# Low halves of the attention probabilities: one short tile on VectorE, twelve tiles on GpSimd in six operations

## What was changed

VectorE forms the low half of tile 12 alone, at step 1 of the next pair (after the last pair, behind all steps). GpSimd forms those of tiles 0 to 11 in six operations of two tiles. The places of the key operations follow the new ends of GpSimd's operations.

```diff
-LO_D = (2, 11)
-LO_P = ((0, 1), (3, 4), (5, 6), (7, 8), (9, 10), (12,))
+LO_D = (12,)
+LO_P = ((0, 1), (2, 3), (4, 5), (6, 7), (8, 9), (10, 11))
 LO_OP = {t: i for i, ts in enumerate(LO_P) for t in ts}
...
-KEY_SLOTS = {(0, 8): 0, (0, 12): 1, (1, 6): 2, (1, 12): 3, (2, 8): 4,
-             (2, 12): 5, (3, 4): 6, (3, 12): 7, (4, 4): 8, (4, 12): 9}
+KEY_SLOTS = {(0, 7): 0, (0, 11): 1, (1, 5): 2, (1, 11): 3, (2, 7): 4,
+             (2, 11): 5, (3, 3): 6, (3, 11): 7, (4, 3): 8, (4, 11): 9}
...
-                        if t and t - 1 in LO_D:
-                            low_probs(g, t - 1)
+                        if t == 1 and started:
+                            low_probs(g - 1, KT - 1)
...
             batches(batch)
             g = B * NP - 1
+            low_probs(g, KT - 1)
             normalise(NP - 1, g)
```

## What the kernel has to compute

```python
scores = jnp.einsum('bhsr,bhlr->bhsl', q_r, k_r)
attn = jax.nn.softmax(scores, axis=-1)
ctx_c = jnp.einsum('bhsl,bld->bhsd', attn, kv_rope)
```

## Where the time went without the edit

| what | value |
|---|---|
| median of 3 runs | 1059.85 us (1059.14 to 1061.44) |
| profiled execution: own time / span | 1060.04 us / 1058.2 us |
| mean granted TensorE clock | 0.955 of full speed |
| TensorE matmul (PE) busy | 978.0 us, 92% |
| VectorE (DVE) busy | 899.4 us, 85% |
| ScalarE (ACT) busy | 665.1 us, 63% |
| GpSimd (POOL) busy | 806.2 us, 76% |

### One profiled run, no edit

The page is one execution under the profiler, slowest core; times in us unless marked ns, Lnnn a source line. Parts: engine busy times, 40 slices in busy tenths (PEclk is TensorE's granted clock), DMA queues, the critical chain, the costliest instruction groups (busy, mean ns, idle before and its releaser), DMA issues.

```text
span 1058.2 us, 33892 instructions
## 1 busy us (share of the span) xinstructions
PE 978.0 (92%) x14398; PEld 622.0 (59%) x14398; DVE 899.4 (85%) x1168; ACT 665.1 (63%) x1259; POOL 806.2 (76%) x534
## 2 busy tenths in 40 slices
PE   5679999999999999999999999999999999998461
PEld 3435666666666666666666666666666666666340
DVE  7579899798979889898979897998989897888558
ACT  2546776576657766576657665776657665766323
POOL 0349988797888978897879788897889786877713
PEclk9979999999999999999999999999999999999555
DMA  9321111011111111011101111111111130100002
GB/s 338 125 59 27 38 33 42 22 37 28 43 24 27 32 33 42 20 37 33 42 22 37 27 42 26 27 32 33 43 19 37 33 107 22 27 20 12 1 1 80
DMA packets 78100, 45.81 MB, mean 43 GB/s; under 512 B 42423, under 2 KB 74486, under 8 KB 77502
## 3 DMA queue, kind: packets, MB, share of 16 engines
q1 hardware_dynamic: 67262, 37.10, 13.5%
q10 hardware_dynamic: 10688, 6.56, 2.2%
HBM read 17.27 MB, written 2.10 MB: 18 GB/s over the span
## 4 chain that ended last, share of the span: by engine, by line
PE 82%; DVE 8%; DMA 3%; ACT 2%; issue 2%; ACTq 1%; SPq 1%; DVEq 0%
PE ps_s L845 16%; PE ps_s L846 15%; PE ps_o L760 9%; PE ps_m L702 9%; PE ps_o L763 9%; PE ps_o L770 9%; PE ps_x L690 4%; PE ps_x L787 3%; DVE mx L1041 1%; DMA plo_all<-wkr_t_dram 1%; PE ps_x L723 1%; PE ps_x L816 1%; ACT big L537 1%; ACTq L496 1%; DVE xnt L1148 1%
## 5 line engine op out<-in xcount | busy, mean ns | idle before, releaser
L229 POOL TENSOR_TENSOR plo_all<-big 128x1024 f16<-128x1024 f32 x320 | 614.7, 1935 | 171.1 <-ACT big L537 169.0
L537 ACT ACTIVATE big<-ps_s 128x512 f32<-128x512 f32 x768 | 450.5, 596 | 258.7 <-PE ps_s L846 223.1
L1041 DVE TENSOR_REDUCE mx<-ps_m 128x2 f32<-128x1024 f32 x384 | 451.8, 1215 | 61.7 <-PE ps_m L702 58.7
L845 PE MATMUL ps_s<-qq,k_hl 128*128 128x512 f16 (+1 forms) x832 | 317.0, 381 | 4.6 <-ACT big L537 4.2
L846 PE MATMUL ps_s<-qq,k_hx 128*128 128x512 f16 (+1 forms) x832 | 316.1, 380 | 0.0
L760 PEld LDWEIGHTS ps_o<-k,big 128*128 128x128 bf16 x3072 | 180.9, 98 | 131.1 <-issue 23.3
L770 PE MATMUL ps_o<-k,plo_all 128*128 128x65 f16 x3072 | 218.3, 193 | 1.6 <-DVE plo_all L229 0.8
L760 PE MATMUL ps_o<-k,big 128*128 128x65 f16 x3072 | 219.0, 193 | 0.2 <-DVE ctx_m L1070 0.2
L763 PE MATMUL ps_o<-k,big 128*128 128x64 f16 x3072 | 219.1, 193 | 0.0
L229 DVE TENSOR_TENSOR plo_all<-big 128x512 f16<-128x512 f32 x128 | 160.4, 1253 | 0.8 <-ACT big L537 0.8
L770 PEld LDWEIGHTS ps_o<-k,plo_all 128*128 128x128 f16 x3072 | 144.6, 97 | 1.8 <-DVE plo_all L229 0.9
(11 more groups left out here) (186 smaller groups left out, 915.6 us busy)
## 6 DMA issues: line engine op xcount, KB each, us to landing
qq<-q_hi SPq DMA_DIRECT2D x128, 32.0 KB, 1.9
qq<-q_hi ACTq DMA_DIRECT2D x128, 32.0 KB, 1.9
qq<-q_lo SPq DMA_DIRECT2D x128, 32.0 KB, 1.9
tables<-kv_dram SPq DMA_DIRECT2D x8, 384.0 KB
xs<-x_dram SPq DMA_DIRECT2D x4, 512.0 KB, 12.9
big<-wq_dram SPq DMA_DIRECT2D x1, 2048.0 KB, 14.6
big<-wo_t_dram SPq DMA_DIRECT2D x1, 2048.0 KB, 18.3
tables<-d_w_dram SPq DMA_DIRECT2D x2, 1024.0 KB, 6.5
```

Source lines behind the costliest of these rows:

```text
L229: eng.tensor_tensor(lo[0:r, c], p[0:r, c], hi[0:r, :], ALU.subtract).then_inc(done, 1)
L537: act.activation(probs(t)[0:r, :], ps_s[0:r, (p * KT + t) % 2, :], ACT.Exp, scale=1.0 / SC).then_inc(p_done, 1)
L845: pe.matmul(ps_s[0:r, j % 2, :], k_hl[par][:, c], qq[p % 4][:, 0, :], start=True, stop=False)
L1041: dve.tensor_reduce(mx[:, u_:v_ + 1:v_ - u_], ps_m[:, i:i + 2, :], AX.X, ALU.max).then_inc(mx_read, 1)
```

## A guess before measuring

The prediction took TensorE to bound the kernel where the change acts. From 1059.85 us it subtracted 1 us of TensorE's gaps, given back by a lighter VectorE, for 1058.9 us, with a range of 1055.5 to 1062.

## Timing with the edit

Slower: a run takes 0.93% more time than it did.

The kernel after the change takes 1070.01 us (median of 3 runs, 1068.53 to 1070.81), against 1059.85 us before: a ratio of 1.0093, with a 95% interval of 1.0078 to 1.0108. It is slower by about 10 us. The profiled execution has a span of 1068.0 us.

What follows compares the result with a forecast made beforehand.

Steps and rivals of the forecast that it cites:

- TensorE bounds the kernel, so only its gaps can grow or shrink: From 100 to 900 us TensorE is busy 99.3 to 100 us of each 100; the change leaves every matmul as is.
- A lighter VectorE may give back about 1 us of TensorE's 7.7 us of gaps: TensorE's gaps, some 3.5 us from 100 to 900 us and 4.2 us from 900 to 980, shrink by about 1 us.
- Tile 12 is wanted at step 5 and formed at step 1, early enough: VectorE forms tile 12's low half at step 1, before it is wanted at step 5; no delay was expected.
- The low half of 65x512 on VectorE takes about 1.3 us: VectorE's one tile of 65x512, with the same 512 columns as the former 1.295 us tiles, takes about 1.3 us.
- VectorE sheds about 1.3 us a pair of heads: Per pair of 14.3 us, VectorE does one tile instead of two of 1.295 us, shedding about 1.3 us.
- GpSimd carries 0.6 us more a pair, and its fullest pair is absorbed: GpSimd's low halves take 11.6 us a pair instead of 11.0; its fullest pair's 0.8 us excess is made up next pair.
- The way to slower that the prediction named: GpSimd's full pair is not absorbed, low halves come 0.8 us late in seven batches: 1065.5 us; slower by over 0.2%: 0.11.

## Review

### Why the prediction was wrong

The prediction was almost no change, 1058.9 us in a range of 1055.5 to 1062; the kernel got slower, to 1070.01 us from 1059.85. The main cause is an order in VectorE's queue. In step 1 of pair 2 of seven of the eight batches the new low half of tile 12 (the last, short tile of keys) stands ahead of `u<-ps_x`, the operation that frees the `ps_x` bank for TensorE's next queries. TensorE waits 1.57 us each time, 11.0 us in all, where it had no such wait before. With `u` put ahead of the low half, and all else as after the change, the kernel took 1060.96 us. With seven such operations put ahead of `u` in the kernel before, it took 1071.01 us.

- **TensorE bounds the kernel, so only its gaps can grow or shrink.** Right. Between 400 and 500 us it was busy for 99.5 us before and 98.0 after, at a granted clock of 1.00 both times.
- **A lighter VectorE may give back about 1 us of TensorE's 7.7 us of gaps.** This is the step that failed. The sum had this gain of 1 us as its only term and none for what the moved low half would delay; that term was 11.0 us of waits. The step treated VectorE's load as a mean over a pair and did not follow the order of its queue at step 1 in pair 2, where the diff puts the low half directly ahead of `post_a`. VectorE's busy time did fall, from 899.4 to 819.9 us, but even without the harmful order (the kernel with `u` ahead of the low half, VectorE busy for 812.4 us) the time was 1060.96 us, no lower than before. A saving was sought where the question was what the moved operation now stands in front of.
- **What the trace before already said.** The weight loads of the queries waited for `u` in all seven places, while the matmuls themselves had no listed wait for it. At the first of them TensorE's matmul before the queries ended at 205.11 us and `u` at 205.08. `u` had no slack left, so whatever was put ahead of it was paid in full: an operation of 1.62 us made a wait of 1.57 us, one of 0.68 us a wait of 0.63. Weight loads (PEld) of the kernel before, from 100 to 980 us (total us, times, longest us):

```profile
PEld ps_x L690 <- DVE u L1090: 3.7, 7, 0.5
```

and of the kernel after:

```profile
PEld ps_x L690 <- DVE u L1090: 14.5, 7, 2.1
```

- **Tile 12 is wanted at step 5 and formed at step 1, early enough.** Right for tile 12: no listed wait is for it. But the operation's own deadline was the wrong one to check. The deadline that it broke was that of its neighbour in the queue.
- **The low half of 65x512 on VectorE takes about 1.3 us.** Over the whole kernel it was 1.59 us in the mean (101.8 us for 64), and 1.62 us at the place that counts. That figure is not one of work: with GpSimd's operation made to wait for the low half there the same operation took 0.68 us, TensorE's seven waits fell to 4.4 us and the kernel took 1064.90 us. So of the 10 us, about half is the position and half is the overlap with GpSimd. After the change the low half began at 203.54 us, while GpSimd's operation ran from 202.72 to 204.62 us, and ended 0.54 us after that, at 205.16; so by these figures it got only about 0.14 us of its 0.68 us done in the 1.08 us beside GpSimd. The Trainium skill, page "SBUF — State Buffer", section "SBUF: two separate sides", says that a VectorE operation with two SBUF inputs and a GpSimd operation that reads SBUF take a shared pair of ports as an exclusive lock, and that the later one blocks until the first has ended. By that rule the low half, whose inputs and GpSimd's are all in SBUF, does its work behind 204.62 us, and but for those 0.14 us the trace agrees.
- **VectorE sheds about 1.3 us a pair of heads.** The size came out, 79.5 us over 64 pairs or 1.24 us, but partly by luck. The low halves gave only 58.6 us of it (from 160.4 to 101.8 us), or 0.92 us a pair; another 34.3 us came from the split of the context into parts, which nobody had touched (from 104.1 to 69.8 us).
- **GpSimd carries 0.6 us more a pair, and its fullest pair is absorbed.** Right as far as the runs show, if a little more in size. Its work rose from 806.2 to 853.7 us, 0.74 us a pair, its low halves took 1.958 us each instead of 1.935, and TensorE's only listed wait for it is one of 0.7 us near the end, which the kernel before had too. The way to slower that the prediction named, 0.8 us for each of seven batches through a late GpSimd, did not occur; seven delays of another kind did.

1.3 us are left between the kernel with `u` put first and the one before (1.0011, interval 1.0001 to 1.0021). In all three kernels with the moved low half one wait of 1.5 us is seen in the last pair, for VectorE's normalised context (L1070), where the kernel before waits 0.2 us for that and 0.8 us for one of its own low halves. That may be part of it; it was not tested. Nor do the parts add up to the microsecond: with the same 11.0 us of waits for `u`, seven extra operations cost 11.3 us and the change 10.2, so the rest of the change, which should cost 1.3 us by the kernel with `u` put first, seems here to save 1.1. What causes differences of this size stays open.

### What to carry to other kernels

When an operation moves to a new place in an in-order queue, look first at what stands directly behind it there, in every variant of the loop body: the rare stages (here one step in 104 of a batch) have other deadlines than the common ones. An operation that another engine's weight loads already wait for has no slack, even when the matmul rows show no wait. And a duration taken from a mean is not the one at the new place: on VectorE it depends on what GpSimd runs at that moment.

### What the runs showed of the hardware

The overlap works both ways. Before the change a GpSimd operation that began at 207.47 us, within VectorE's low half of 207.39 to 208.07 us, took 2.36 us, where the one at 203.58 us took 1.89. It hits small operations as well. After the change, `ve<-mv` on VectorE (128x2 elements) took 0.91 us when it began at 208.00 us within GpSimd's operation of 206.99 to 208.88 us, while it took 0.17 us in the kernel before, where it began at 207.31 us, with GpSimd idle until 207.47. Its mean over all eight rose from 0.168 to 0.818 us. VectorE's `u`, with one input in PSUM and one in SBUF, was not held up: before the change it ran from 204.40 us for 0.68 us within GpSimd's operation of 203.58 to 205.47 us, as long as it took with GpSimd idle.

The first two rows are of the kernel before, the other two of the kernel after:

```profile
207.39 0.68 DVE L229 TENSOR_TENSOR plo_all<-big 128x512 f16<-128x512 f32 x1
207.47 2.36 POOL L229 TENSOR_TENSOR plo_all<-big 128x1024 f16<-128x1024 f32 x1 [2.00 <-ACT big L537]
...
208.00 0.91 DVE L1102 TENSOR_SCALAR ve<-mv 128x2 f32<-128x2 f32 x1
...
206.99 1.89 POOL L229 TENSOR_TENSOR plo_all<-big 128x1024 f16<-128x1024 f32 x1 [2.37 <-ACT big L537]
```

The split of the context on VectorE (`ctx_hl`, L1076, two inputs in SBUF) fell from 1.652 us in the mean before the change to 1.108 us after it, though nothing in it was changed; that its overlap with GpSimd shifted is likely, and was not tested.
